# A macaron block's prologue reordered: all expert weights staged at once, and GpSimd splits w1 of three experts before its first row sends

**Trace summary.** The page is one execution under the profiler, slowest core; times in us unless marked ns, Lnnn a source line. Parts: engine busy times, 40 slices in busy tenths (PEclk is TensorE's granted clock), DMA queues, the critical chain, the costliest instruction groups (busy, mean ns, idle before and its releaser), DMA issues.

```text
span 518.4 us, 15532 instructions
## 1 busy us (share of the span) xinstructions
PE 437.7 (84%) x4664; PEld 390.6 (75%) x4664; DVE 433.0 (84%) x1393; ACT 362.6 (70%) x808; POOL 300.9 (58%) x307
## 2 busy tenths in 40 slices
PE   7663149999999999999897985799999999999930
PEld 3553039999999999985786975498889999999930
DVE  8888969889999998768999897689987777777771
ACT  3899158888888888875417653588778888888830
POOL 1177877777777655542000677767677776444460
PEclk9555569999999999999999999699999999999975
DMA  7433645534333322217000111643345554232266
GB/s 263 167 109 114 166 90 126 125 90 93 83 82 84 80 53 59 54 43 289 12 0 1 38 57 48 106 82 74 84 115 112 92 87 79 52 57 66 40 238 243
DMA packets 83328, 49.92 MB, mean 96 GB/s; under 512 B 70670, under 2 KB 73488, under 8 KB 83252
## 3 DMA queue, kind: packets, MB, share of 16 engines
q1 hardware_dynamic: 74164, 31.99, 26.1%
q0 software_dynamic: 9088, 16.94, 11.4%
HBM read 17.25 MB, written 23.24 MB: 78 GB/s over the span
## 4 chain that ended last, share of the span: by engine, by line
PE 59%; DVE 23%; ACT 6%; DMA 5%; issue 4%; SPq 0%; POOL 0%; DVEq 0%; ACTq 0%; POOLq 0%
PE bank L1416 12%; PE bank L1418 12%; PE bank L1417 12%; PE bank L1436 6%; PE bank L1437 6%; PE bank L1438 6%; DVE wst L1179 2%; DVE bn L768 2%; DVE xres L1063 2%; ACT xn L533 2%; PE bank L1387 2%; DMA y<-yout,meta 2%; PE bank L1430 1%; PE bank L1368 1%; DVE rows L804 1%
## 5 line engine op out<-in xcount | busy, mean ns | idle before, releaser
L488 POOL DMA_INDIRECT y<-yout,meta x156 | 162.4, 1041 | 96.4 <-ACT yout L641 54.5
L471 POOL DMA_INDIRECT rows<-rows,slot_i x128 | 136.5, 1066 | 107.8 <-DVE slot_i L864 69.2
L1179 DVE SCALAR_TENSOR_TENSOR wst<-bank,bias,wst 128x256 f32<-128x256 f32 x312 | 149.6, 481 | 47.6 <-ACT wst L623 46.2
L1416 PE MATMUL bank<-xt_t,w1h 128*128 128x256 f16 x624 | 172.0, 276 | 19.4 <-ACT bias L619 12.4
L623 ACT ACTIVATE wst<-bank,bias 128x256 f32<-128x256 f32 x312 | 146.9, 474 | 47.4 <-PE bank L1418 39.0
L1418 PE MATMUL bank<-xt_t,w1l 128*128 128x256 f16 x624 | 171.9, 275 | 0.0
L1417 PE MATMUL bank<-xt_t,w1h 128*128 128x256 f16 x624 | 171.9, 275 | 0.0
L1436 PE MATMUL bank<-w2h,wst 128*128 x624 | 120.6, 219 | 0.3
L1438 PE MATMUL bank<-w2h,wst 128*128 x624 | 120.1, 219 | 0.0
L1437 PE MATMUL bank<-w2l,wst 128*128 x624 | 120.0, 219 | 0.0
L1185 DVE TENSOR_TENSOR wst<-wst 128x512 f16<-128x512 f32 x156 | 107.7, 690 | 3.2 <-ACT wst L631 2.4
(11 more groups left out here) (230 smaller groups left out, 506.4 us busy)
## 6 DMA issues: line engine op xcount, KB each, us to landing
wst<-in_w_t SPq DMA_DIRECT2D x8, 512.0 KB, 5.2
yin<-y SPq DMA_DIRECT2D x8, 512.0 KB, 5.3
y<-yout,meta POOLq DMA_INDIRECT x156, 2.8
rows<-padrow SPq DMA_DIRECT2D x18, 130.0 KB
xres<-in_x SPq DMA_DIRECT2D x8, 256.0 KB, 4.6
wst<-in_w_t SPq DMA_DIRECT2D x8, 256.0 KB, 6.0
rows<-rows,slot_i POOLq DMA_INDIRECT x128, 2.5
wst<-y SPq DMA_DIRECT2D x4, 512.0 KB, 5.8
```

The source lines that it names most:

```text
L471: pool.indirect_dma_start(out=rows_dram[f], out_offset=bass.IndirectOffsetOnAxis(ap=slot_i[:, k, f, g, t:t + 1], axis=0), in_=rows[:, k, g ...
L488: pool.indirect_dma_start(out=y_dram[f], out_offset=bass.IndirectOffsetOnAxis(ap=meta_i[:, t % METAS, r, 0:1], axis=0), in_=yout[:, t % OU ...
L1179: V.scalar_tensor_tensor(act[:, j, :], up_bank(f, t, j)[:, SLOT:], bias[:, HB + j, t:t + 1], gate[:, j, :], ALU.add, ALU.mult).then_inc(s_ ...
L1416: T.matmul(o, w1h[:, bass.ds(at, P)], xt_t[:, t % STEP, 0, :], start=True, stop=False)
```

**Starting point.**

- Times of three executions: 520.83, 521.06, 522.83 us
- Profiled execution's own time, and its span: 520.11 us, 518.4 us
- Busy: PE / DVE / ACT / POOL: 437.7 / 433.0 / 362.6 / 300.9 us
- Window 60 to 70 us: PE / DVE / ACT / POOL busy: 0.65 / 7.61 / 4.38 / 8.29 us
- Window 70 to 80 us: PE / DVE / ACT / POOL busy: 7.71 / 6.63 / 5.48 / 7.64 us
- Window 80 to 90 us: PE / DVE / ACT / POOL busy: 10.00 / 9.82 / 7.81 / 7.79 us
- Granted PE clock at 50 to 70 us, 70 to 80, 80 to 90: 0.50, 0.87, 1.00 of full speed

**Reference program.**

```python
def expert(xf, wa, ba, wb, bb):                 # wa [1024,128], wb [128,512]
    h1, h2 = split(xf @ wa.T + ba, 2)
    return (silu(h1) * h2) @ wb.T + bb

def ffn(x):
    logits = x @ router_w.T + router_b          # 8 experts
    val, idx = top_k(logits, 2)
    return sum_k softmax(val)[k] * expert_{idx[k]}(x)

x = x + 0.5 * ffn(layernorm(x))
x = x + lru(layernorm(x))                       # complex linear recurrence along each sequence
x = x + 0.5 * ffn(layernorm(x))                 # the same weights again
```

**Modification.**

- All weights are loaded at the start, without waiting for a buffer: w1 of six experts into `wst`, of two into `yout`, w2 of all eight into `yin`, which are idle then. The w2 loads come last.
- GpSimd splits w1 of experts 0 to 2 (scale in place, copy to fp16, subtract) before its first row send. ScalarE and VectorE split w1 of the other five, and w2 in four pairs of experts, after everything that the first tile's up product needs. PE waits for w2 and its bias only at the first `down`.
- The second copy of a sequence's rows (`second_row`) is made by a DMA from SyncE's queue instead of two ScalarE copies, in both halves of the block.
- The choices of sequences 1 and 2 run interleaved on VectorE, that of 3 beside the slots of 1, those of 2 beside the tile table; slots of sequence 3 move ahead of the first tile. PE's logits, transposes and ranks are reordered to fit.
- The output bias becomes one matmul of 256 columns with a one-hot left operand (`pick_e`) instead of two of 128, and its eight experts' rows are split by three small VectorE operations.

```diff
-STAGED = 4
+STAGED = 6
...
-        wst = sb("wst", [P, STAGED, 2 * HID + HB * P])
+        wst = sb("wst", [P, STAGED, 2 * HID])
...
+        w2st = yin[:, :, :, :, :].rearrange("p i k t d -> p (i k t d)")
+
+        def w1st(e):
+
+            if e < STAGED:
+                return wst[:, e, :]
+            flat = yout[:, :, :, :].rearrange("p i r d -> p (i r d)")
+            return flat[:, (e - STAGED) * 2 * HID:(e - STAGED + 1) * 2 * HID]
...
-            for e in range(NE):
-                if e == STAGED:
-                    for dst, src in small:
-                        sp.dma_start(dst, src).then_inc(s_small, 16)
-                if e >= STAGED:
-
-                    sp.wait_ge(s_wl, 2 * (e - STAGED + 1))
-                sp.dma_start(wst[:, e % STAGED, 0:2 * HID], w1_t[:, e, :]).then_inc(s_w[e % STAGED], 16)
-                sp.dma_start(wst[:, e % STAGED, 2 * HID:], w2_t[:, e, :]).then_inc(s_w[e % STAGED], 16)
+                if 1 <= g < LATE:
+                    load_w1(g - 1)
+            for e in range(2, NE):
+                load_w1(e)
+            for dst, src in small:
+                sp.dma_start(dst, src).then_inc(s_small, 16)
+            for i in range(NE // 2):
+                sp.dma_start(w2st[:, i * 2 * HB * P:(i + 1) * 2 * HB * P].rearrange("p (e w) -> p e w", e=2),
+                             w2_t[:, 2 * i:2 * i + 2, :]).then_inc(s_w2, 16)
+
+            def second_row(f, g):
+
+                sp.wait_ge(s_low, f * BATCH + g + 1)
+                for half in range(2):
+                    ts = slice(half * GT // 2, (half + 1) * GT // 2)
+                    sp.dma_start(rows16[:, 1, g, ts, :], rows16[:, 0, g, ts, :]).then_inc(s_row[g][half], 16)
...
+                for g in range(BATCH if f == 0 else LATE):
+                    second_row(f, g)
...
+            for e in range(BY_POOL):
+                at = slice(e * 2 * HID, (e + 1) * 2 * HID)
+                pool.wait_ge(s_w1[e], 16)
+                pool.tensor_scalar(w1st(e), w1st(e), WS, None, ALU.mult).then_inc(s_w1hp, 1)
+                pool.wait_ge(s_w1hp, 2 * e + 1)
+                pool.tensor_copy(w1h[:, at], w1st(e)).then_inc(s_w1hp, 1)
+                pool.wait_ge(s_w1hp, 2 * e + 2)
+                pool.tensor_tensor(w1l[:, at], w1st(e), w1h[:, at], ALU.subtract).then_inc(s_w1lp, 1)
...
-            def second_row(f, g):
-
-                act_e.wait_ge(s_low, f * BATCH + g + 1)
-                for half in range(2):
-                    ts = slice(half * GT // 2, (half + 1) * GT // 2)
-                    nc.scalar.copy(rows16[:, 1, g, ts, :], rows16[:, 0, g, ts, :]).then_inc(s_row, 1)
...
             def weight_high(e):
-                act_e.wait_ge(s_w[e % STAGED], 32 * (e // STAGED + 1))
-                nc.scalar.mul(w1h[:, e * 2 * HID:(e + 1) * 2 * HID], wst[:, e % STAGED, 0:2 * HID], WS).then_inc(s_wh, 1)
-                nc.scalar.mul(w2h[:, e * HB * P:(e + 1) * HB * P], wst[:, e % STAGED, 2 * HID:], WS).then_inc(s_wh, 1)
-
+                act_e.wait_ge(s_w1[e], 16)
+                nc.scalar.mul(w1h[:, e * 2 * HID:(e + 1) * 2 * HID], w1st(e), WS).then_inc(s_w1h, 1)
+
+            def second_high(i):
+                if i == 0:
+                    act_e.wait_ge(s_w2, 16 * (NE // 2))
+                at = slice(i * 2 * HB * P, (i + 1) * 2 * HB * P)
+                nc.scalar.mul(w2h[:, at], w2st[:, at], WS).then_inc(s_w2h, 1)
 
             act_e.wait_ge(s_ones, 1)
             table_for(ACT.Exp, 0)
-            def second_bias():
-
-                act_e.wait_ge(s_small, 16 * 10)
-                nc.scalar.mul(b2b[:, 1, :], b2b[:, 0, :], WS * WS).then_inc(s_b2, 1)
-                act_e.wait_ge(s_b2, 1)
-                nc.scalar.copy(b2h[:, 0, 0:NE * P], b2b[:, 1, :]).then_inc(s_b2, 1)
-                act_e.wait_ge(s_b2, 2)
-                nc.scalar.mul(b2h[:, 1, 0:NE * P], b2h[:, 0, 0:NE * P], ident[0:2, 0:1]).then_inc(s_b2, 1)
-
+            act_e.wait_ge(s_pick, 1)
+            nc.scalar.copy(pick_e[:, :, :], of_pair[:, :].unsqueeze(2).to_broadcast([P, NE, P])).then_inc(s_picked, 1)
             rows_of(0, 0)
-            for g in range(BATCH):
-                if g + 1 < BATCH:
-                    normalise(number["ffn", 0, g + 1])
-                    high_part(0, g + 1)
-                    if g > 0:
-                        weight_high(g - 1)
-                    transposed(number["ffn", 0, g + 1])
-                else:
-                    second_bias()
-                    for e in range(BATCH - 2, NE - 3):
-                        weight_high(e)
-                exp_dif(0, g)
-                second_row(0, g)
+            for g in range(1, BATCH):
+                normalise(number["ffn", 0, g])
+                if g < LATE:
+                    high_part(0, g)
+                transposed(number["ffn", 0, g])
+                if g == 1:
+                    exp_dif(0, 0)
+                if g < LATE:
+                    weight_high(BY_POOL + g - 1)
+            high_part(0, LATE)
+            weight_high(5)
+            exp_dif(0, 1)
+            exp_dif(0, 2)
             act_e.wait_ge(s_b1t, 1)
             nc.scalar.copy(b1t[0:SEGS, :], y_ps[0][0:SEGS, 0:P]).then_inc(s_b1c, 1)
-            for e in range(NE - 3, NE):
+            for e in range(6, NE):
                 weight_high(e)
+            exp_dif(0, LATE)
+            for i in range(NE // 2):
+                second_high(i)
...
             def weight_low(e):
-                for i, (hi, lo, a, b) in enumerate(((w1h, w1l, 0, 2 * HID), (w2h, w2l, 2 * HID, 2 * HID + HB * P))):
-                    w = b - a
-                    dve.wait_ge(s_wh, 2 * e + i + 1)
-
-                    wait(dve, s_wl, 2 * e + i)
-                    V.scalar_tensor_tensor(lo[:, e * w:(e + 1) * w], wst[:, e % STAGED, a:b], WS, hi[:, e * w:(e + 1) * w],
-                                           ALU.mult, ALU.subtract).then_inc(s_wl, 1)
+                dve.wait_ge(s_w1h, e - BY_POOL + 1)
+
+                wait(dve, s_w1l, e - BY_POOL)
+                at = slice(e * 2 * HID, (e + 1) * 2 * HID)
+                V.scalar_tensor_tensor(w1l[:, at], w1st(e), WS, w1h[:, at], ALU.mult, ALU.subtract).then_inc(s_w1l, 1)
+
+            def second_low(i):
+                dve.wait_ge(s_w2h, i + 1)
+
+                wait(dve, s_w2l, i)
+                at = slice(i * 2 * HB * P, (i + 1) * 2 * HB * P)
+                V.scalar_tensor_tensor(w2l[:, at], w2st[:, at], WS, w2h[:, at], ALU.mult, ALU.subtract).then_inc(s_w2l, 1)
...
             together(measured(0))
-            together(scales(0, 1))
-            together(measured(1))
+            together(scales(0, 1), measured(1), destinations())
             together(scales(1, 1), measured(2))
+            together(measured(3))
+            row_parts(0, 0)
             dve.wait_ge(s_route, 16 * 2)
-            row_parts(0, 0)
-            together(measured(3))
             together(choose(0, 0), scales(2, 1))
-            weights_and_slots(0, 0)
+            together(row_weights(0, 0), slots(0, 0), scales(3, 1))
             row_parts(0, 1)
-            together(choose(0, 1), scales(3, 1))
-            weights_and_slots(0, 1)
-            weight_low(0)
+            weight_low(3)
             row_parts(0, 2)
-            together(choose(0, 2))
-            weight_low(1)
-            dve.wait_ge(s_small, 16 * 10)
+            dve.wait_ge(s_small, 16 * 11)
             V.tensor_scalar(b1g[:, :, HB:2 * HB], b1g[:, :, HB:2 * HB], WS, None, ALU.mult).then_inc(s_b1u, 1)
-            weights_and_slots(0, 2)
+            together(choose(0, 1), choose(0, 2))
+            weight_low(4)
+            together(row_weights(0, 1), slots(0, 1), choose(0, 3))
+            together(tile_table(0, BATCH), row_weights(0, 2), slots(0, 2))
             row_parts(0, 3)
-            together(choose(0, 3))
-            together(tile_table(0, BATCH))
-            weight_low(2)
             together(tile_list(0, 0))
-            dve.wait_ge(s_b2, 3)
-            link(V.tensor_tensor(b2b[:, 0, :], b2b[:, 1, :], b2h[:, 0, 0:NE * P], ALU.subtract))
-            V.scalar_tensor_tensor(b2p[0:2, :], b2b[:, 0, :], ident[0:2, 1:2], b2h[:, 1, 0:NE * P],
-                                   ALU.mult, ALU.add).then_inc(s_b2, 1)
-            for e in range(3, NE):
-                weight_low(e)
+            weight_low(5)
+            weight_low(6)
+            weight_low(7)
+            together(row_weights(0, LATE), slots(0, LATE))
+            second_bias()
+            for i in range(NE // 2):
+                second_low(i)
...
-                if f == 0 and t == 0:
-                    weights_and_slots(0, LATE)
...
-            for g in range(BATCH):
-                logits(0, g)
-                if g + 1 < BATCH:
-                    transpose_rows(g + 1)
-                rank(0, g)
-                if g == 2:
-                    bias_rows()
+            logits(0, 0)
+            transpose_rows(1)
+            rank(0, 0)
+            logits(0, 1)
```

(141 more changed lines are left out.)

**After the run.** Slower: a run takes 2.0% more time than it did.

The changed kernel takes 532.46 us (median of four, 531.92 to 533.67) against 521.78 us before (520.83 to 522.83). The ratio is 1.0205, 95% interval 1.0175 to 1.0235. The prediction was 513 us.

The account below looks back on a forecast made before the run. PE was taken as saturated from 80 us on; reaching saturation 8 us earlier, with a late send start costing a few microseconds of the gain, was to give 513 us, 80% range 507.5 to 518.5.

Parts of the forecast that it names:

- The gain in the prologue: Before the first tile: first expert matmul near 58 us instead of 69.35, and PE saturated 8 us earlier than before.
- ScalarE's waits of 7.17 and 4.00 us for weight loads: ScalarE's idles in the prologue, waiting for a buffer; with all loads issued early both (11.2 us) were to vanish.
- GpSimd's nine operations: Weight splits of 1024 columns, at most about 2.2 us each, about 11 us together by VectorE's 1.23, ending between 20 and 29.
- 6 to 8 us earlier: VectorE free for the first tile by that much, losing three w1 low parts (3.7 us) and hiding one choice (roughly 4).
- A pause of GpSimd before its 13th send: In GpSimd's row sends, to absorb part of a late start; a start at 28 us costs a few microseconds of gain.
- What the prologue saves should arrive at the end almost whole: From 80 us on PE is saturated, so time saved before the first tiles should shorten the whole kernel almost equally.
- The way to slower that was named: GpSimd's splits near 3.7 us each, sends past 40 us, second tile's rows after 80: about 527 us; slower by over 0.5%: 0.07.

**Why the prediction was wrong.**

The prediction was 513 us (507.5 to 518.5) with a chance of 0.07 for slower by over 0.5%; it came out at 532.46 us against 521.78.

**Main cause: a term that the prediction did not have, 0.20 us of PE time more in each of 78 tiles.** It summed the prologue alone and took PE's work per tile as unchanged. The change also replaced the two bias matmuls of each tile (128 columns each, 128-row operands) by one of 256 columns with 64-row operands: fewer instructions and as many columns. On this stream the 64-row weight load is not drawn ahead under the matmul before it, nor the following 128-row load under the bias matmul. From the start of a tile's last product with w1 (`up`) to its first product with w2 (`down`) it took 0.42 instead of 0.22 us, and a tile 4.28 instead of 4.07 us, where PE is the bottleneck. Taking the same bias matmul over 128 rows, with zeros in the added ones, brought the changed kernel from 532.5 to 522.7 us; taking the old kernel's bias matmuls over 64 rows brought that from 522.0 to 534.4 us.

The Trainium skill's page "TensorE: Matmul & The Clock Gate" (Part 2, "Step-by-step: what each phase is for") says that PE pulls weight loads ahead of matmuls in flight when the row groups do not conflict or the load goes to the background buffer. The 128-row loads among 128-row products here behave so; the 64-row load, and the 128-row load behind it, did not. The Trainium skill's line on small row counts on that page ("Why this matters for your kernels"), that a matmul of 32 rows takes as long as one of 128, agrees with the single lengths (280 against 273 ns for 64 and 128 rows), and says nothing of the switch, which cost the time.

**The gain in the prologue, forecast as 8 us, was 0.7 us (first `down` product at 78.9 instead of 79.6 us), because the splits on GpSimd held VectorE up.** Two steps were right: ScalarE's waits of 7.17 and 4.00 us for weight loads vanished, and GpSimd's nine operations ended at 27.7 us, inside the 20 to 29 us forecast. What was left out is that some of VectorE's operations are held while GpSimd's run: one on 128x64 elements took 2.17 us beside a GpSimd subtraction and 0.22 us without. The chain that leads to the first row send runs at that time, and from the same operation to that send's slots it took 24.1 us, against 16.0 us without the splits on GpSimd. So the first send came at 32.6 instead of 24.1 us, the second tile's rows came late and PE waited 5.09 us for them. VectorE ended its low parts of w1 at 62.5 instead of 67.6 us, and with those of w2 it was done at 70.1 instead of 68.3 us, where 6 to 8 us earlier was forecast. A pause of GpSimd before its 13th send was expected to absorb part of a late start; there is none in the trace of before, where the 13th send follows at 41.25 us after 0.30 us like the others. With the bias matmul over 128 rows, leaving the splits to ScalarE and VectorE put the first send at 24.9 us and the first `down` product at 68.6 instead of 80.0 us, and took the kernel from 522.7 to 518.2 us.

The Trainium skill's page "SBUF — State Buffer" ("Who interferes with whom") says that VectorE and GpSimd share a pair of ports as an exclusive lock, held for a whole instruction, and that a VectorE instruction with two SBUF inputs contends with a GpSimd instruction that reads SBUF. Beside GpSimd's subtraction the trace agrees: the held operation started 0.03 us after GpSimd's and ended 0.08 us after it. Beside the multiplication in place it does not throughout: while that ran from 15.44 to 18.21 us, a VectorE operation with two SBUF inputs (128x8 elements, at 16.88 us) took its ordinary 0.14 us.

**"What the prologue saves should arrive at the end almost whole" failed too.** The prediction took PE's saturation from 80 us on as a reason for that. With neither the 64-row bias nor the splits on GpSimd, the first `down` product came 11.0 us earlier than before the change (68.6 us), but the last one of that half only 0.8 us earlier. The row sends are a second stream on GpSimd, paced by its own sends of rows and results (four of about 1.3 us for each tile of 4.07 us): its first row send went at 24.1 us before the change and at 24.9 us in this run, its last at 143.6 and 147.1 us, and PE idled 6.9 us in three waits for rows. PE was seen to be saturated, and the slack of the stream behind it was not looked up: in the trace of before, SyncE's queue already waited 2.1 us for rows.

**The way to slower that was named**, GpSimd's splits taking 3.7 us each and the second tile's rows loaded after 80 us, did not happen: the operations took 2.79, 1.04 and 2.12 us, where "at most about 2.2 us" was forecast for each, and the second tile started at 73.3 us.

Open: with the bias matmul over 128 rows the changed kernel came to 522.7 us, not to the about 517 us that 15 us less of PE time would give; the stages differ by one to two microseconds each way, and these small differences were not traced to causes. Which of the two transitions, into or out of 64 rows, would cost without the other was not tried; the starts show about 0.10 us lost going in and 0.10 us going out (0.205 and 0.212 us instead of 0.109 us each for the same product over 128 rows). Why GpSimd's multiplication held VectorE's operations only part of the time (one at 15.49 us took 1.00 us, those from 16.4 to 18.2 us their ordinary length) is open too.

**What to carry to other kernels.**

Read a diff of a prologue for what it changes in the steady state: an operand's row count in a matmul repeated per tile weighs more here than ten microseconds of set-up, and padding with zero rows to the neighbours' 128 cost nothing here (0.218 us for the step that took 0.221 us before the change). Before moving elementwise work to GpSimd, look whether VectorE's small operations on the critical chain run at that time; GpSimd's own duration is not its price. And before a gain ahead of a saturated engine is booked as a gain at the end, find the next stream that feeds it and its slack, here the row sends.

**What the runs showed of the hardware that was not expected.**

- Matmuls with 64-row operands among 128-row ones added 0.20 us per tile at a granted clock of 1.00, in two kernels with different operands, while the length of one of 256 columns was 280 against 273 ns. Two 64-row matmuls in a row (the kernel before with its bias cut to 64 rows) and one of twice the columns (the changed kernel) cost the same: 0.419 and 0.417 us for the step that takes 0.22 us with 128 rows.
- GpSimd's multiplication in place of 128x1024 fp32 elements took 2.77 to 2.79 us, longer than its subtraction of two operands into fp16 (2.12 us) and than its cast (1.04 us). A subtraction held a VectorE operation of 0.22 us for 2.17 us; beside the multiplication some operations were held for about 1 us and the others ran at their ordinary length.
